# A DLRM tower on Trainium2: table splits and id conversions ahead of ScalarE's one-hot rows, GpSimd subtracting for the wide tables

**Profile.** One profiled execution on the slowest core, in us unless ns is written; L12 is line 12 of the kernel. 1 busy time (PEld: TensorE's weight loads), 2 busy tenths in 40 slices (PEclk: granted clock), 3 DMA queues, 4 the chain that ended last, 5 costly groups with the idle time before them and its releaser, 6 DMA issues.

```text
span 585.6 us, 12298 instructions
## 1 busy us (share of the span) xinstructions
PE 567.4 (97%) x5220; PEld 171.2 (29%) x5220; DVE 525.5 (90%) x528; ACT 397.0 (68%) x268; POOL 383.0 (65%) x405
## 2 busy tenths in 40 slices
PE   3889999999999999999999999999999999999997
PEld 0322323323233233222323232322322323322232
DVE  6699999999999999988999999888999999999972
ACT  7799898989979979468978995396959712000012
POOL 6777777777777777777777777777777777500000
PEclk9999999999999999999999999999999999999999
DMA  8348502203221302101302300300302022001000
GB/s 276 81 135 236 146 15 72 64 15 81 55 51 51 86 16 51 50 14 44 95 13 51 86 14 14 87 15 14 87 15 50 15 49 50 12 1 37 1 1 1
DMA packets 24758, 32.90 MB, mean 56 GB/s; under 512 B 8616, under 2 KB 16568, under 8 KB 24704
## 3 DMA queue, kind: packets, MB, share of 16 engines
q1 hardware_dynamic: 11152, 24.96, 14.5%
q0 software_dynamic: 12800, 6.58, 6.6%
q10 hardware_dynamic: 752, 0.57, 0.4%
HBM read 21.52 MB, written 0.07 MB: 37 GB/s over the span
## 4 chain that ended last, share of the span: by engine, by line
PE 94%; DVE 2%; ACT 1%; DMA 1%; issue 1%; SPq 0%; DVEq 0%; ACTq 0%
PE t_ps L931 40%; PE h_ps L944 33%; PE misc_ps L913 13%; PE misc_ps L968 4%; PE misc_ps L998 1%; PE t_ps L968 1%; DVE one_hot L745 1%; DMA vectors_sb<-in_vectors 1%; DVE products L767 1%; DVE products L730 0%; ACT one_hot L600 0%; ACT hot_ids_h L582 0%; PE misc_ps L980 0%; PE misc_ps L963 0%; PE t_ps L951 0%
## 5 line engine op out<-in xcount | busy, mean ns | idle before, releaser
L767 DVE TENSOR_TENSOR products<-t_ps,windows 128x1024 f32<-128x1024 f32 x400 | 467.1, 1215 | 35.9 <-PE t_ps L931 32.9
L560 POOL DMA_INDIRECT x_rows<-in_cold_rows,ids_sb x400 | 382.4, 956 | 121.9 <-issue 121.6
L931 PE MATMUL t_ps<-windows,w_sb 32*128 32x512 f32 x1600 | 257.9, 641 | 1.4 <-DVE products L767 1.4
L944 PE MATMUL h_ps<-products,dw_sb 128*16 128x512 f32 x1600 | 210.4, 598 | 0.6 <-DVE products L767 0.6
L600 ACT ACTIVATE one_hot<-hot_ids_h,vectors_sb 125x2048 bf16<-125x2048 f16 x92 | 180.8, 1990 | 4.4 <-PE misc_ps L913 3.5
L606 ACT ACTIVATE one_hot<-one_hot 125x2048 bf16<-125x2048 bf16 x92 | 172.8, 1903 | 2.4 <-issue 1.2
L931 PEld LDWEIGHTS t_ps<-windows,w_sb 32*128 32x128 f32 x1600 | 83.8, 184 | 108.6 <-issue 58.6
L913 PE MATMUL misc_ps<-one_hot,hot_parts 125*32 125x512 bf16 x1056 | 77.6, 392 | 7.2 <-DVE hot_parts L735 4.7
L944 PEld LDWEIGHTS h_ps<-products,dw_sb 128*16 128x16 f32 x1600 | 26.3, 94 | 153.0 <-issue 78.7
L913 PEld LDWEIGHTS misc_ps<-one_hot,hot_parts 125*32 125x32 bf16 x1056 | 30.3, 99 | 71.1 <-issue 53.6
L635 ACT ACTIVATE a<-misc_ps,vectors_sb 128x512 f32<-128x512 f32 x6 | 4.1, 684 | 66.4 <-PE misc_ps L968 66.4
(11 more groups left out here) (50 smaller groups left out, 90.4 us busy)
## 6 DMA issues: line engine op xcount, KB each, us to landing
windows<-windows SPq DMA_DIRECT2D x80, 128.0 KB
x_rows<-in_cold_rows,ids_sb POOLq DMA_INDIRECT x400
hot_ids_h<-hot_ids_dram SPq DMA_DIRECT2D x12, 512.0 KB
products<-in_hot_rows SPq DMA_DIRECT2D x3, 512.0 KB, 5.6
w_sb<-in_w_rows SPq DMA_DIRECT2D x1, 896.0 KB
dw_sb<-in_dw SPq DMA_DIRECT2D x4, 216.0 KB, 4.5
w_sb<-in_w_rows SPq DMA_DIRECT2D x1, 832.0 KB, 7.3
w_sb<-in_w_rows SPq DMA_DIRECT2D x1, 704.0 KB, 4.5
```

The lines of the kernel that those rows point to most:

```text
L560: pool.indirect_dma_start(x_rows[:, g - HOT_GROUPS, t, :], None, cold_rows[:, :], bass.IndirectOffsetOnAxis(ap=rows_sb[:, b, g - HOT_GROUP ...
L767: dve.tensor_tensor(products[:, m % RING, :, :], t_ps[:, m % SLOTS, :, :], factor, ALU.mult).then_inc(multiplied, 1)
L931: last = pe.matmul(t_ps[:, m % SLOTS, at, :], w_sb[s * E:(s + 1) * E, i * P:(i + 1) * P], window(b, ROUNDS[i][s][0])[s * E:(s + 1) * E, :] ...
L944: last = pe.matmul(h_ps[QUAD * s:QUAD * s + D, :], dw_sb[:, GROUP * i + s, :], products[:, m % RING, in_slot(b, i, s // 2).index(s), :], s ...
```

**Old kernel.**

| what | value |
|---|---|
| time, median of 3 | 587.11 us |
| the profiled execution's own time / its span | 587.43 us / 585.6 us |
| TensorE matmuls busy | 567.4 us (97%) |
| VectorE busy | 525.5 us (90%) |
| ScalarE busy | 397.0 us (68%) |
| GpSimd busy | 383.0 us (65%) |
| chain of work that ended last | PE 94%, DVE 2%, ACT 1%, DMA 1%, issue 1% |
| one-hot rows by ScalarE | 92, 1990 + 1903 ns each |
| one-hot comparisons by VectorE | 47, 612 ns mean (halves among them) |
| products by VectorE | 400, 1215 ns each |
| GpSimd indirect DMA | 400, 956 ns each |

**Reference program.**

```python
e = stack([tbl_f[ids[:, f]] for f in range(40)], axis=1)      # 2048 x 40 x 32, f32
xi, xj = e[:, idx_i, :], e[:, idx_j, :]                       # all 780 pairs
t = einsum('bpe,pef->bpf', xi, W)
p = einsum('bpf,bpf->bp', t, xj)
h = p @ dense_w + dense_b                                     # 780 -> 16
z = layernorm(h) * gamma + beta
h = relu(concat([z, dense_ctx]) @ W_top1 + b_top1)            # 32 -> 512
h = relu(h @ W_top2 + b_top2)                                 # 512 -> 256
y = h @ W_top3                                                # 2048 x 1
```

**Change tried.** ScalarE's list ahead of the loop is reordered, so that splits and conversions stand before one-hot rows; of the one-hot rows of the three first lookups it makes two (chunk 0 of group 1, chunk 7 of group 2) in place of three, and it no longer starts the wide table's middle part inside the loop. VectorE's list moves `split_low(0)` before `split_rest(1)`. Both subtractions for the wide tables go from VectorE (in rounds 0 and 2) to GpSimd, between indirect DMAs of group 4. The lists that deal lookups, one-hot rows, transposes and the MLP to rounds are drawn anew; the third lookup's last 6 units stand at round 1, and the wide lookup starts at round 4, not 3. Number of matmuls and of products stays.

```diff
 BITES = [
     {**spread_out(0, 2, {
-         0: 4, 2: 2}, FIRST_UNITS),
+         1: 6}, FIRST_UNITS),
      **spread_out(0, WIDE_GROUP, {
-         3: 6, 5: 5, 6: 4, 7: 6, 8: 3, 9: 4, 10: 2}),
+         4: 6, 5: 6, 6: 6, 7: 6, 8: 1, 9: 5}),
...
-FIRST_BY_ACT = {(0, k): (CHUNKS - 1,) for k in range(HOT_GROUPS)}
+FIRST_BY_ACT = {(0, 1): (0,), (0, 2): (CHUNKS - 1,)}
 SQUARES = [
-    at_rounds(0, WIDE_GROUP, (0, 1, 1, 2, 2, 4, 6), (0, 2, 4, 5, 6, 8, 9)) +
+    at_rounds(0, WIDE_GROUP, (0, 0, 3, 3, 5, 5), (1, 2, 6, 7, 8, 9)) +
...
 EQUALS = [
-    at_rounds(0, WIDE_GROUP, (2, 4, 6), (1, 3, 7)) + at_rounds(1, 0, (9,), (2,)) + at_rounds(1, 1, (22, 25), (3, 5)) +
+    at_rounds(0, WIDE_GROUP, (1, 4, 5, 5), (0, 3, 4, 5)) + at_rounds(1, 1, (18, 20, 24), (2, 3, 4)) +
...
 TURNS_AFTER = [
-    {6: (0, 4), 13: (0, 6), 22: (0, 7), 29: (0, 8), 37: (0, 9), 48: (1, 3)},
+    {7: (0, 4), 16: (0, 6), 22: (0, 7), 30: (0, 8), 38: (0, 9), 48: (1, 3)},
...
-WIDE_REST_AFTER, WIDE_MIDDLE_AFTER, WIDE_LOW_AFTER = 0, 1, 2
+WIDE_REST_BEFORE, WIDE_LOW_BEFORE = 4, 7
...
         @block.gpsimd
+            def split_rest(k):
+                pool.wait_ge(high_parts, table_no(k) + 1)
+                pool.tensor_tensor(stage_rows(k), stage_rows(k), table_part(k, 0), ALU.subtract).then_inc(wide_rest_left, 1)
+
+            def split_low(k):
+                pool.wait_ge(middle_parts, table_no(k) + 1)
+                pool.wait_ge(wide_rest_left, 1)
+                pool.tensor_tensor(table_part(k, 2), stage_rows(k), table_part(k, 1), ALU.subtract).then_inc(wide_low_parts, 1)
...
                 for t in range(TURNS):
+                    if (b, g) == (0, HOT_GROUPS + 1) and t == WIDE_REST_BEFORE:
+                        split_rest(WIDE_GROUP)
+                    if (b, g) == (0, HOT_GROUPS + 1) and t == WIDE_LOW_BEFORE:
+                        split_low(WIDE_GROUP)
...
         @block.scalar
             convert(0)
             split_high(0)
             split_high(1)
+            split_middle(0)
             convert(1)
-            split_middle(0)
-            act.wait_ge(vectors_in, 16)
-            square_ids(0, CHUNKS - 1)
-            one_minus_square(0, CHUNKS - 1)
             split_middle(1)
             split_high(2)
+            act.wait_ge(vectors_in, 16)
+            square_ids(1, 0)
+            one_minus_square(1, 0)
+            evacuate_hot(0, 0)
+            split_middle(2)
+            convert(2)
+            split_high(WIDE_GROUP)
             act.dma_start(matrices_sb[:, :], matrices).then_inc(matrices_in, 16)
             act.dma_start(ids_sb[:, 2:, :, :], ids[:, 2:, :, :]).then_inc(later_cold_ids_in, 16)
-            square_ids(1, CHUNKS - 1)
-            one_minus_square(1, CHUNKS - 1)
-            split_middle(2)
-            evacuate_hot(0, 0)
-            convert(2)
-            split_high(WIDE_GROUP)
+            evacuate_hot(0, 1)
             square_ids(2, CHUNKS - 1)
             one_minus_square(2, CHUNKS - 1)
-            evacuate_hot(0, 1)
+            split_middle(WIDE_GROUP)
...
-                    if b == 0 and i == WIDE_MIDDLE_AFTER:
-                        split_middle(WIDE_GROUP)
...
         @block.vector
             compare_first(0, 2, 4)
+            split_low(0)
             split_rest(1)
-            split_low(0)
             compare_first(0, 4, CHUNKS)
             split_low(1)
-            compare_first(1, 0, 4)
+            compare_first(1, 0, 3)
             split_rest(2)
-            compare_first(1, 4, CHUNKS)
+            compare_first(1, 3, CHUNKS)
...
-                    if b == 0 and i == WIDE_REST_AFTER:
-                        split_rest(WIDE_GROUP)
-                    if b == 0 and i == WIDE_LOW_AFTER:
-                        split_low(WIDE_GROUP)
...
         @block.tensor
             def look_up(b, k, first, end):
                 if first == 0:
-                    pe.wait_ge(low_parts, table_no(k) + 1)
+                    if k == WIDE_GROUP:
+                        pe.wait_ge(wide_low_parts, 1)
+                    else:
+                        pe.wait_ge(low_parts, table_no(k) + 1)
```

More of the change, by code:

```diff
@@ L124 @@
     {**spread_out(0, 2, {
-         0: 4, 2: 2}, FIRST_UNITS),
+         1: 6}, FIRST_UNITS),
      **spread_out(0, WIDE_GROUP, {
-         3: 6, 5: 5, 6: 4, 7: 6, 8: 3, 9: 4, 10: 2}),
+         4: 6, 5: 6, 6: 6, 7: 6, 8: 1, 9: 5}),
      **spread_out(1, 0, {
-         12: 1, 13: 3, 14: 3, 15: 1, 16: 1, 18: 1, 19: 1, 20: 1, 21: 3, 22: 5, 23: 4}),
+         11: 1, 13: 1, 15: 2, 16: 3, 17: 5, 18: 2, 19: 2, 21: 5, 23: 3}),
      **spread_out(1, 1, {
-         24: 3, 25: 2, 26: 2, 27: 1, 28: 1, 29: 4, 30: 3, 31: 1, 32: 2, 33: 3, 34: 2}),
+         24: 5, 25: 1, 26: 1, 27: 1, 28: 1, 29: 3, 30: 3, 31: 2, 32: 1, 33: 5, 34: 1}),
@@ L132 @@
      **spread_out(1, 2, {
-         35: 2, 36: 3, 37: 4, 38: 1, 39: 1, 40: 1, 41: 1, 42: 1, 43: 1, 45: 1, 47: 2, 48: 6})},
+         36: 1, 37: 1, 38: 5, 39: 2, 40: 1, 41: 1, 42: 2, 43: 1, 44: 1, 45: 2, 46: 1, 47: 1, 48: 5})},
     {**spread_out(1, WIDE_GROUP, {
-         0: 2, 1: 3, 2: 4, 3: 4, 4: 4, 5: 2, 6: 6, 7: 5}),
+         0: 3, 1: 2, 2: 5, 3: 3, 4: 3, 5: 5, 6: 4, 7: 5}),
      **spread_out(2, 0, {
-         8: 4, 9: 2, 10: 2, 11: 3, 12: 2, 13: 4, 14: 5, 15: 2}),
+         8: 1, 9: 3, 10: 2, 11: 3, 12: 6, 13: 4, 14: 3, 15: 2}),
@@ L138 @@
      **spread_out(2, 1, {
-         18: 1, 19: 3, 20: 3, 21: 3, 22: 2, 23: 4, 24: 3, 25: 2, 26: 3}),
+         18: 2, 19: 2, 20: 2, 21: 4, 22: 2, 23: 2, 24: 6, 25: 3, 26: 1}),
      **spread_out(2, 2, {
-         40: 1, 41: 1, 42: 2, 43: 4, 44: 6, 45: 2, 46: 2, 47: 3, 48: 3})},
+         41: 2, 42: 3, 43: 2, 44: 2, 45: 4, 46: 5, 47: 4, 48: 2})},
     {**spread_out(3, 0, {
-         0: 1, 1: 5, 2: 2, 3: 3, 4: 4, 5: 1, 6: 2, 7: 1, 8: 3, 9: 2}),
+         0: 1, 1: 2, 2: 1, 3: 2, 4: 3, 5: 4, 6: 3, 7: 2, 8: 2, 9: 1, 10: 1, 11: 2}),
@@ L144 @@
      **spread_out(3, 1, {
-         13: 4, 14: 6, 15: 2, 17: 1, 18: 1, 19: 1, 20: 1, 21: 3, 22: 2, 23: 2, 24: 1}),
+         14: 5, 15: 1, 16: 4, 17: 2, 18: 5, 19: 3, 20: 2, 21: 2}),
      **spread_out(3, 2, {
-         39: 2, 40: 2, 41: 3, 42: 3, 43: 2, 44: 2, 45: 2, 46: 1, 47: 1, 48: 6})},
+         37: 3, 38: 2, 39: 1, 40: 1, 41: 2, 42: 3, 43: 1, 44: 1, 45: 2, 46: 2, 47: 4, 48: 2})},
     {**spread_out(3, WIDE_GROUP, {
-         0: 3, 1: 2, 2: 1, 3: 2, 4: 4, 5: 5, 6: 1, 7: 1, 8: 3, 9: 3, 10: 5})}]
@@ L150 @@
-FIRST_BY_ACT = {(0, k): (CHUNKS - 1,) for k in range(HOT_GROUPS)}
+         0: 1, 1: 2, 2: 3, 3: 2, 4: 6, 5: 3, 6: 3, 7: 2, 8: 4, 9: 4})}]
+FIRST_BY_ACT = {(0, 1): (0,), (0, 2): (CHUNKS - 1,)}
 SQUARES = [
-    at_rounds(0, WIDE_GROUP, (0, 1, 1, 2, 2, 4, 6), (0, 2, 4, 5, 6, 8, 9)) +
[L153 to L165, removed]
@@ new lines @@
+    at_rounds(0, WIDE_GROUP, (0, 0, 3, 3, 5, 5), (1, 2, 6, 7, 8, 9)) +
+    at_rounds(1, 0, (7, 10, 12, 12, 12, 16, 17, 17), (0, 1, 2, 3, 4, 5, 6, 7)) +
+    at_rounds(1, 1, (17, 18, 23, 24, 27), (0, 1, 5, 6, 7)) +
+    at_rounds(1, 2, (27, 30, 31, 31, 36, 37, 39), (0, 2, 3, 4, 5, 6, 7)) +
+    at_rounds(1, WIDE_GROUP, (39, 40, 40, 41, 42), (0, 1, 2, 3, 4)),
+    at_rounds(1, WIDE_GROUP, (0, 0, 0, 1), (5, 6, 7, 9)) + at_rounds(2, 0, (4, 4, 8, 8, 8), (1, 2, 4, 5, 6)) +
+    at_rounds(2, 1, (11, 13, 14, 17, 18, 20, 20), (1, 2, 3, 4, 5, 6, 7)) +
@@ L166 @@
+    at_rounds(2, 2, (26, 27, 30, 35, 37, 38), (0, 1, 2, 5, 6, 7)) + at_rounds(3, 0, (40, 42, 43, 46), (0, 1, 2, 3)),
+    at_rounds(3, 0, (0, 1, 1, 4), (4, 5, 6, 7)) + at_rounds(3, 1, (5, 5, 7, 16, 17, 18, 18), (0, 1, 2, 3, 5, 6, 7)) +
+    at_rounds(3, 2, (22, 26, 26, 33, 34, 37, 37, 37), (0, 1, 2, 3, 4, 5, 6, 7)) +
+    at_rounds(3, WIDE_GROUP, (41, 45, 47, 47), (0, 1, 2, 3)),
+    at_rounds(3, WIDE_GROUP, (2, 2, 4, 4, 7), (4, 6, 7, 8, 9))]
 EQUALS = [
-    at_rounds(0, WIDE_GROUP, (2, 4, 6), (1, 3, 7)) + at_rounds(1, 0, (9,), (2,)) + at_rounds(1, 1, (22, 25), (3, 5)) +
+    at_rounds(0, WIDE_GROUP, (1, 4, 5, 5), (0, 3, 4, 5)) + at_rounds(1, 1, (18, 20, 24), (2, 3, 4)) +
@@ L168 @@
     at_rounds(1, 2, (33,), (1,)),
[L169 to L172, removed]
+    at_rounds(1, WIDE_GROUP, (2,), (8,)) + at_rounds(2, 0, (6, 7, 12), (0, 3, 7)) + at_rounds(2, 1, (12,), (0,)) +
+    at_rounds(2, 2, (32, 34), (3, 4)),
+    at_rounds(3, 1, (16,), (4,)),
+    at_rounds(3, WIDE_GROUP, (3,), (5,))]
 ACT_MADE = {**FIRST_BY_ACT, **{(b, k): [c for events in SQUARES for _, (b2, k2, c) in events if (b2, k2) == (b, k)]
@@ L182 @@
 TURNS_AFTER = [
[4 rows of a table removed]
-WIDE_REST_AFTER, WIDE_MIDDLE_AFTER, WIDE_LOW_AFTER = 0, 1, 2
[4 rows of a table added]
+WIDE_REST_BEFORE, WIDE_LOW_BEFORE = 4, 7
 MLP_AFTER = [
     {},
[11 rows of a table removed]
-NORM_AFTER = [None, 24, 14, 14]
[11 rows of a table added]
+NORM_AFTER = [None, 24, 18, 14]
 IDS_AFTER = [{1: 5, 2: 6, 3: 7, 4: 8}, {1: 9, 2: 10, 3: 11, 4: 12}, {1: 13, 3: 14}, {}]
@@ L403, in interaction_tower @@
         low_parts = sem("low_parts")
+        wide_rest_left = sem("wide_rest_left")
+        wide_low_parts = sem("wide_low_parts")
```

(5 more changed lines are left out.)

**Estimate beforehand.** TensorE, busy 567.4 of 585.6 us, was taken to bound the kernel, so round 0's start counts, set by VectorE and ScalarE. Gains of 2.6 + 0.6 = 3.2 us gave 583.9 us, range 581.8 to 586.4 us.

**After the run.** Run time stayed within half a per cent, up by 0.45%.

The changed kernel takes 589.68 us (median of 10 executions, 588.39 to 591.82) beside 587.01 us before (586.43 to 587.60): ratio 1.0045, 95% interval 1.0036 to 1.0054. It is slower by 0.45%, where 583.9 us were forecast. Its profiled execution took 590.71 us with a span of 588.9 us, 3.3 us more than the 585.6 us before.

What follows compares the result with a forecast made beforehand.

Steps and rivals of the forecast that it cites:

- The head of the kernel: Ahead of the loop: earlier table parts and third conversion start round 0 at about 31.4 us, not 34.00; 2.6 us gained.
- The relief of VectorE in the loop: In the loop's early rounds: VectorE loses two subtractions of 1.48 us; 0.6 us gained, counting TensorE's wait and slow clock.
- the redrawn lists: In the loop: dealing the work to rounds anew was counted as nothing.
- the gathers held back: Group 4: GpSimd subtractions of at most 5.0 us delay gathers by 10 us; about 588.6 us, slower given 0.07.
- the strongest way to the other side: GpSimd's two subtractions delay group 4's gathers, TensorE stands before rounds 4 and 8: about 588.6 us; slower given 0.07.
- the rival: Before rounds 4 and 8: TensorE waits as GpSimd's subtractions delay group 4 by 10 us; 588.6 us, slower given 0.07.

**Why the prediction was wrong.**

**The cause of the loss.** The change makes the kernel slower because the fifth of ten groups of fields (group 4), whose rows GpSimd gathers, is late for round 8 of the first block: TensorE stands 6.35 us there, and then works at 1.2 GHz for some 5 us more. With both subtractions put back on VectorE and all the rest of the change kept, that wait is 0.80 us, the clock does not fall, and the kernel takes 586.22 us, 0.19% less than before, where the full change takes 589.68 us, 0.45% more. With nothing but the two subtractions moved to GpSimd, the kernel of before goes from 587.25 to 592.78 us; 2.2 us of that are a later start of round 0, by comparisons of VectorE that a subtraction held up.

**The head of the kernel: right in size.** The prediction had round 0 start at 31.4 us in place of 34.00, by an earlier low part of table 0 and an earlier third conversion. It started at 31.04 us; the first lookup moved from 13.28 to 12.02 us (forecast 12.3), the conversion from 26.42 to 20.46 us (forecast 22). One detail missed: the last one-hot rows were to wait for nobody, but they stood behind transposes for which VectorE waited 1.47 us, for gathers of the first gathered group.

**The relief of VectorE in the loop: right in kind, too small.** Two subtractions fewer were priced at 0.6 us with the clock. From round 0 to round 7 the changed kernel took 20.17 us; with both subtractions back on VectorE and the rest kept it took 22.97. That is 2.80 us for 2.96 us of subtractions: VectorE paces these rounds, so nearly each microsecond taken off it counts.

**A term put at nothing: the redrawn lists.** With the subtractions on VectorE in both, the new lists took 29.45 us from round 0 to round 9, and the old ones 28.27. So in these two traces the lists cost 1.2 us (a wait of 0.80 us before round 8 among it), which is part of why even the kernel with the subtractions put back stays 2.3 us above the forecast of 583.9 us, though inside its range.

**The step that failed: the gathers held back, put at nothing in the sum.** The prediction named the gathers of group 4 as the strongest way to the other side, for 588.6 us, but its sum has no term for them, and it gave slower a chance of 0.07. It had a bound on the subtraction's length (5.0 us, against 2.63 us measured), but it did not work out how much slack the gathers had. That the rival's time lies near the measured one is in part luck: the gathers were held back by 4.3 us and not 10, and TensorE stood before round 8 alone, not before round 4 as well. Two lines of the trace before show the slack:

```profile
46.87 0.94 POOL L560 DMA_INDIRECT x_rows<-in_cold_rows,ids_sb  x1 [0.30 <-issue]
...
53.83 0.43 DVE L774 STREAM_TRANSPOSE windows<-x_rows 128x256 f32<-128x256 f32 x1
```

The last gather of the group was issued at 46.87 us, VectorE asked for it at 53.83 us, and it was not kept waiting, so between issue and use there were 7.0 us. The landing can take nearly all of that: in the changed kernel it took 6.7 us, since the weights for later rounds fill the DMA engines at that time (share 1.00, up to 394 GB/s). With those loads held back until group 4 has landed it took 2.5 us, and the kernel 587.11 us, the time of before. So by the landing time of the changed kernel the slack was about 0.2 us; that is an estimate, as the trace before does not show when the gather landed. The change used it up from both ends: the gather was issued 4.3 us later (51.15), and VectorE, being early, asked 2.3 us sooner (51.49), though the list has the transpose one round later. The sum, 6.6 us less 0.2, is the 6.40 us that VectorE waited. Over a third of the lateness is thus made by the gain: a consumer that comes earlier needs a producer that does too.

The Trainium skill, page "GPSIMD Engine Reference", section "3.1 Elementwise — side-by-side cycle accounting", has 4497 ns on GpSimd and 2293 ns on VectorE for an f32 addition of 2048 elements a partition. By length that is an estimate of 2.8 us and 1.4 us for 1280; the traces have 2.63 and 1.48 us, so they agree within 7%. The length was not what went wrong; its place in the queue of gathers was.

**What the wait cost on top.** VectorE waited with round 7's products still to be made between the two halves of the transpose. With the first half moved behind those products the kernel took 586.95 us, and TensorE's wait was 1.00 us; some of that was a loss moved into round 3. During the wait of 6.35 us the granted clock fell to 0.50, and round 8 took 4.28 us, where the same round took 2.27 us at 1.00 with the subtractions back on VectorE.

**A second cost of GpSimd's subtractions, not forecast.** A 16-bit comparison of VectorE that meets one is held until the subtraction has ended: 3.50 us in place of 0.74 with the loads held and the first subtraction one gather earlier, and, for half a row, 2.83 in place of 0.48 with it one gather later. In the profiled execution of the change they miss each other by 0.3 us (the comparison ends at 37.73, GpSimd starts at 37.99), and while TensorE waits for group 4 a delay there would be hidden. With the loads held the time was 588.36 us with the subtraction moved onto the comparisons, 587.13 us with it moved off most of them, and 587.11 us with it left in its place, so a gain from avoiding them is not shown. How often they meet in the changed kernel, and what part of its 3.4 us between its fastest and slowest execution this makes, stays open: only one execution was traced.

The Trainium skill, page "SBUF — State Buffer", section "Who interferes with whom", states that VectorE and GpSimd share a pair of SBUF ports as an exclusive lock, which a `tensor_scalar` in a 2-port mode takes and a VectorE instruction with at most one SBUF input outside those modes does not need. The traces agree: comparisons were held, and products, whose one input lies in PSUM, took 2.35 us for two beside a subtraction (at 32.32 us) as without one.

**What to carry to other kernels.**

Before work is put on an engine that has 35% idle time, look for what else it feeds: here its queue is a row of gathers at a steady pace, and 5.3 us of subtractions put into it moved the last gather of the group back by 4.3 us. From the trace take the slack of the first consumer behind that place: the time from issue to use, less the time to land under the traffic of that moment. Then subtract both what the move adds and what the rest of the change brings the consumer forward. Earlier compute also brings earlier bulk loads (the first of them was issued at 43.25 us in place of 47.29); hold them back where a small transfer on the path would share the DMA engines with them.

**What the runs showed of the hardware.**

- An indirect gather of 128 rows of 32 f32 (16 KB) landed 2.5 us after the start of its issue with the DMA engines nearly idle (share under 0.10), and 6.7 us after it with their share at 1.00. The Trainium skill, page "DMA: Bandwidth & Descriptors", section "Queues, rings and completion order", has each DMA engine take turns between its queues packet by packet; that a small transfer is slowed by others in other queues agrees with it.
- GpSimd's subtraction of 1280 f32 a partition takes 2.63 us, VectorE's 1.48 us; GpSimd's own length was 2.62 to 2.72 us whether a comparison met it or not, it was VectorE that waited.
- A gather that GpSimd begins while VectorE subtracts, with both inputs in SBUF, is held up in its turn: with the subtractions back on VectorE two gathers took 2.19 and 2.11 us in place of 0.94, and two ahead of the loop of the kernel before took 1.97 and 1.82 us.
- After waits of TensorE early in the loop of 1.41 us (the kernel before) and 1.85 us (loads held, first subtraction later) the granted clock was 0.50 for about 3.4 and 6.8 us. After waits of 1.74 us (loads held) and 1.99 us (first half of the transposes moved) it stayed at 1.00. What such a fall costs differs: with the loads held, three executions at a mean clock of 1.000 took 585.7 us on average and three at 0.994 took 588.8 us, and what made TensorE wait is in that too; of the kernel before, five at 1.000 took 587.4 us and twenty at 0.997 took 587.2 us.
